# Float32r products of high and low parts in the gated network of a decoder's first block

### Which function is being tuned?

```python
def _L0_attn_ref(x, ...):
    ...
    attn_out = _ln(out @ o_w.T, onorm_w, onorm_b)
    x = x + gamma1 * attn_out
    h2 = _ln(x, ln2_w, ln2_b)
    mlp = jax.nn.silu(h2 @ gate_w.T) * (h2 @ up_w.T) @ down_w.T
    return x + gamma2 * mlp
```

### What was edited?

Each operand of the network's products is split into a high part, the value rounded to float32r, and a low part, the rest, in float32r too. A product is the sum of three float32r products: high x high, low weight x high, high weight x low. ScalarE rounds the weights and GpSimd subtracts, both in the stretch ahead of the network. VectorE writes the network's input a second time in float32r and subtracts, and for each hidden slice adds a copy and a subtraction to its multiplication. The first slice's products with the low part of the input are put behind the second half's output projection. The hidden slices' high and low parts have one set of buffers for both halves, so the second half's first copy waits for the first half's down projection.

```diff
+        self.address = {}
+
         def sb(name, cols, dt=F32):
+            self.address[name] = -(-nc.sbuf_base // 32) * 32
...
+    def rounded(self, name, over, off, cols):
+
+        return self.nc.alloc_sbuf_tensor_at(name, [P, cols], F32R, offset=self.address[over] + 4 * off)
...
-    Wg, Wu, Wd = view(A, 2048, 2, FF), view(A, 4096, 2, FF), view(A, 6144, FC, D)
     cosT, blk = view(Bt, 0, 2, S), view(Bt, 1024, P)
-    hpad = view(Bt, 2048, 2, B, S + 3)
+    hpad = view(Bt, 1152, 2, B, S + 3)
...
-    hid = [at(b, K, FC, S) for b in range(B)]
-    sil = [[at(b, 6 * K + j * S, S) for j in range(2)] for b in range(B)]
+    W_high = [k.rounded(f"mlp_{n}_high", "arena_b", o, 2 * FF) for n, o in (("gate", 4096), ("up", 6144), ("down", 2048))]
+    W_low = [k.rounded(f"mlp_{n}_low", "arena_a", o, 2 * FF) for n, o in (("gate", 2048), ("up", 4096), ("down", 6144))]
+    W_raw = [A[:, o:o + 2 * FF] for o in (2048, 4096, 6144)]
+    h2_high = [view(k.rounded(f"h2_{n}_high", over, o, DC * S), 0, DC, S)
+               for n, (over, o) in enumerate((("arena_b", K), ("work", E + K)))]
+    h2_low = [view(k.rounded(f"h2_{n}_low", "work", n * E, DC * S), 0, DC, S) for n in range(B)]
+    hid_high = view(k.rounded("hidden_high", "work", K, FC * S), 0, FC, S)
+    low_a, low_b = k.rounded("hidden_low_a", "work", 5 * K, 5 * S), k.rounded("hidden_low_b", "work", 15 * K, 3 * S)
+    hid_low = [view(low_a, j * S, S) for j in range(5)] + [view(low_b, j * S, S) for j in range(3)]
+    hid = [view(w, 16 * K + S + j * S, S) for j in range(2)]
+    sil = [view(Bt, j * S, S) for j in range(2)]
...
-    padded, scalars, shifted, x_early = k.signals("pool", 4)
+    padded, scalars, shifted, x_early, mlp_low = k.signals("pool", 5)
+    (mlp_high,) = k.signals("act", 1)
+    h2_top, h2_rest, hid_top, hid_rest = k.signals("dve", 4)
...
@@ -384,33 +401,46 @@
         ln3.var(pe, 0, beats=4)
         ln4.mean(pe, 0, x2_done(1), beats=14)
         ln4.var(pe, 0, beats=6)
-        pe.wait_ge(*mlp_in(1))
+        pe.wait_ge(*mlp_low(4))
         for n in range(B):
             if n == 0:
                 k.beat(k.bank(1), 12)
                 pe.wait_ge(*v_out(2))
-            pe.wait_ge(*ln4.out(n + 1))
+            else:
+                pe.wait_ge(*h2_rest(2 * n + 2))
             for m in range(FC):
                 i = n * FC + m
                 if i >= 2:
                     pe.wait_ge(*silu(i - 1))
-                project(pe, GATE[i % 2], Wg, h2[n], m).then_inc(*gated.up())
+                widen_high(pe, GATE[i % 2], 0, n, m)
+                if i:
+                    widen_low(pe, GATE[i % 2], 0, n, m).then_inc(*gated.up())
                 if i >= 2:
                     pe.wait_ge(*hidden(i - 1))
-                project(pe, UP[i % 2], Wu, h2[n], m).then_inc(*upped.up())
+                widen_high(pe, UP[i % 2], 1, n, m)
+                if i:
+                    widen_low(pe, UP[i % 2], 1, n, m).then_inc(*upped.up())
                 if n == 0:
                     second_half(pe, m)
+                if i == 0:
+                    pe.wait_ge(*h2_rest(2))
+                    widen_low(pe, GATE[0], 0, n, m).then_inc(*gated.up())
+                    widen_low(pe, UP[0], 1, n, m).then_inc(*upped.up())
                 if n and nxt and m == 2:
                     nxt.mean(pe, 0, resid(1))
                 if n and nxt and m == 4:
                     nxt.var(pe, 0)
-            pe.wait_ge(*hidden(FC * n + FC))
+            pe.wait_ge(*mlp_low(6))
             if n:
                 pe.wait_ge(*resid(1))
             for m in range(DC):
                 for kt in range(FC):
-                    mm = pe.matmul(k.bank(m), Wd[:, kt, m * P:(m + 1) * P], hid[n][:, kt, :], start=kt == 0,
-                                   stop=kt == FC - 1)
+                    if m == 0:
+                        pe.wait_ge(*hid_rest(FC * n + kt + 1))
+                    o = kt * D + m * P
+                    pe.matmul(k.bank(m), W_high[2][:, o:o + P], hid_high[:, kt, :], start=kt == 0, stop=False)
+                    pe.matmul(k.bank(m), W_low[2][:, o:o + P], hid_high[:, kt, :], start=False, stop=False)
+                    mm = pe.matmul(k.bank(m), W_high[2][:, o:o + P], hid_low[kt], start=False, stop=kt == FC - 1)
                 mm.then_inc(*downed.up())
         if nxt:
             nxt.mean(pe, 1, resid(2))
@@ -418,6 +448,20 @@
     def enter(pe, what, bank, b):
         for m in range(DC):
             mm = project(pe, bank + m, W[what], xc[b], m)
+        return mm
+
+    def widen_high(pe, bank, which, n, m):
+        for c in range(DC):
+            o = c * FF + m * P
+            if n == 0 and m == 0:
+                pe.wait_ge(*h2_top(c + 1))
+            pe.matmul(k.bank(bank), W_high[which][:, o:o + P], h2_high[n][:, c, :], start=c == 0, stop=False)
+            pe.matmul(k.bank(bank), W_low[which][:, o:o + P], h2_high[n][:, c, :], start=False, stop=False)
+
+    def widen_low(pe, bank, which, n, m):
+        for c in range(DC):
+            o = c * FF + m * P
+            mm = pe.matmul(k.bank(bank), W_high[which][:, o:o + P], h2_low[n][:, c, :], start=False, stop=c == DC - 1)
         return mm
...
         attended(act, 0)
+        act.wait_ge(*mlp_in(1))
+        mlp_split(act, 0)
         ln3.square(act, 0)
         values(act, 1, 2)
         ln3.root(act, 0)
+        mlp_split(act, 1)
+        mlp_split(act, 2)
         ln4.square(act, 0)
         ln4.root(act, 0)
...
                 act.wait_ge(*gated(i + 1))
-                if m >= 2:
+                if i >= 2:
                     act.wait_ge(*hidden(i - 1))
-                act.activation(sil[n][m % 2], k.bank(GATE[i % 2]), ACT.Silu).then_inc(*silu.up())
+                act.activation(sil[m % 2], k.bank(GATE[i % 2]), ACT.Silu).then_inc(*silu.up())
                 if n and nxt and m == 3:
                     nxt.square(act, 0)
         if nxt:
             act.preload_act_table_set(LN_EXP)
             nxt.root(act, 0)
+
+    def mlp_split(act, which):
+        for j in range(2):
+            o = slice(j * FF, (j + 1) * FF)
+            act.activation(W_high[which][:, o], W_raw[which][:, o], ACT.Copy).then_inc(*mlp_high.up())
...
         remember(dve, 1)
-        ln4.scale(dve, 0)
+        h2_enter(dve, 0)
         recall(dve, 1)
+        h2_finish(dve, 0)
+        dve.wait_ge(*x_early(1))
         for n in range(B):
             for m in range(FC):
                 i = n * FC + m
@@ -597,12 +652,36 @@
                     second_half_vector(dve, m)
                 dve.wait_ge(*silu(i + 1))
                 dve.wait_ge(*upped(i + 1))
-                dve.tensor_tensor(hid[n][:, m, :], k.bank(UP[i % 2]), sil[n][m % 2], OP.mult).then_inc(*hidden.up())
+                dve.tensor_tensor(hid[m % 2], k.bank(UP[i % 2]), sil[m % 2], OP.mult).then_inc(*hidden.up())
+                if i == FC:
+                    dve.wait_ge(*downed(DC))
+                dve.wait_ge(*hidden(i + 1))
+                dve.tensor_copy(hid_high[:, m, :], hid[m % 2]).then_inc(*hid_top.up())
+                dve.wait_ge(*hid_top(i + 1))
+                dve.tensor_tensor(hid_low[m], hid[m % 2], hid_high[:, m, :].bitcast(F32), OP.subtract).then_inc(*hid_rest.up())
                 if n and m == 1:
                     close(dve, 0)
                 if n and nxt and m == 3:
                     nxt.centre(dve, 0)
         close(dve, 1)
+
+    def h2_enter(dve, n):
+        dve.wait_ge(*ln4.rooted(n + 1))
+        for c in range(DC):
+            dve.tensor_tensor(h2[n][:, c, :], h2[n][:, c, :], tmp[n], OP.mult).then_inc(*ln4.scaled.up())
+            dve.wait_ge(*ln4.scaled(2 * n + c + 1))
+            dve.tensor_scalar(h2_high[n][:, c, :], h2[n][:, c, :], k.col("L0_attn_ln2_w", c), k.col("L0_attn_ln2_b", c),
+                              OP.mult, OP.add).then_inc(*h2_top.up())
+
+    def h2_finish(dve, n):
+        for c in range(DC):
+            dve.tensor_scalar(h2[n][:, c, :], h2[n][:, c, :], k.col("L0_attn_ln2_w", c), k.col("L0_attn_ln2_b", c),
+                              OP.mult, OP.add).then_inc(*ln4.out.up())
+        for c in range(DC):
+            dve.wait_ge(*ln4.out(2 * n + c + 1))
+            dve.wait_ge(*h2_top(2 * n + c + 1))
+            dve.tensor_tensor(h2_low[n][:, c, :], h2[n][:, c, :], h2_high[n][:, c, :].bitcast(F32),
+                              OP.subtract).then_inc(*h2_rest.up())
...
         if m == 6:
-            ln4.scale(dve, 1)
+            h2_enter(dve, 1)
+            h2_finish(dve, 1)
...
+        for j in range(2):
+            mlp_rest(pool, j)
         for b in range(B):
+            if b:
+                for j in range(2, 6):
+                    mlp_rest(pool, j)
             pool.wait_ge(*x2_done(b + 1))
             pool.tensor_tensor(k.X[:, :, half(b)], k.X[:, :, half(b)], r3[b], OP.add).then_inc(*x_early.up())
+
+    def mlp_rest(pool, j):
+        which, o = j // 2, slice(j % 2 * FF, (j % 2 + 1) * FF)
+        pool.wait_ge(*mlp_high(j + 1))
```

(3 more changed lines are left out.)

### What does the profiler show before the change?

One profiled execution on the slowest core, in us unless ns is written; L12 is line 12 of the kernel. 1 busy time (PEld: TensorE's weight loads), 2 busy tenths in 40 slices (PEclk: granted clock), 3 DMA queues, 4 the chain that ended last, 5 costly groups with the idle time before them and its releaser, 6 DMA issues.

```text
span 1686.7 us, 22273 instructions
## 1 busy us (share of the span) xinstructions
PE 1589.9 (94%) x7467; PEld 814.0 (48%) x7467; DVE 1030.1 (61%) x2136; ACT 903.3 (54%) x1744; POOL 430.4 (26%) x545
## 2 busy tenths in 40 slices
PE   8999998999999899999997999999998999999998
PEld 3344454446666344444334555555343444555446
DVE  7622135573325699999748888888358526555515
ACT  5331324343335587877656778888334745555613
POOL 0000100000000355555304566565120102333300
PEclk9999999999999999999998999999998999999999
DMA  6000100110000000000055321010146110000000
GB/s 241 1 0 0 44 1 1 38 74 1 0 1 20 7 13 10 20 10 26 5 182 191 105 61 30 29 44 16 63 115 195 37 75 30 12 23 12 1 0 25
DMA packets 37159, 74.11 MB, mean 44 GB/s; under 512 B 4475, under 2 KB 23419, under 8 KB 35611
## 3 DMA queue, kind: packets, MB, share of 16 engines
q1 hardware_dynamic: 37046, 72.68, 13.4%
HBM read 55.79 MB, written 16.78 MB: 43 GB/s over the span
## 4 chain that ended last, share of the span: by engine, by line
PE 63%; DVE 7%; ACT 4%; issue 4%; SPq 1%; DMA 1%; POOL 1%; PEldq 0%; PEld 0%; DVEq 0%; POOLq 0%; ACTq 0%
PE ps L2289 6%; PE ps L1873 3%; PE ps L1401 3%; PE ps L1420 3%; PE ps L3208 3%; PE ps L1849 3%; PE ps L1895 3%; PE ps L2278 3%; PE ps L3173 3%; PE ps L3183 3%; PE ps L3228 2%; PE ps L2300 2%; PE ps L1859 2%; PE ps L3201 2%; PE ps L3241 2%
## 5 line engine op out<-in xcount | busy, mean ns | idle before, releaser
L2544 POOL TENSOR_TENSOR work<-work,arena_b 128x512 f32<-128x512 f32 x128 | 168.0, 1315 | 116.4 <-ACT work L2408 116.4
L2498 DVE CUSTOM_DVE_ANT_0 work<-ps,arena_a 128x1024 f32<-128x1024 f32 x128 | 154.6, 1209 | 0.7 <-PE ps L2278 0.7
L2390 ACT ACTIVATE work<-work,small 128x1024 f32<-128x1024 f32 x128 | 146.7, 1146 | 4.7 <-DVE small L2498 4.6
L2289 PE MATMUL ps<-identity,work 128*128 128x128 f32 x1024 | 139.0, 277 | 6.0 <-ACT work L2408 1.8
L2289 PEld LDWEIGHTS ps<-identity,work 128*128 128x128 f32 x1024 | 115.0, 142 | 54.6 <-issue 29.4
L3390 POOL TENSOR_SCALAR ctx_keys<-ctx_keys,small 128x128 f32<-128x128 f32 (+3 forms) x128 | 67.2, 539 | 172.9 <-DVE small L3315 172.9
L2510 DVE TENSOR_TENSOR work<-ps,arena_b 128x512 f32<-128x512 f32 x128 | 87.8, 686 | 32.8 <-PE ps L2289 30.8
L2408 ACT ACTIVATE work<-ps 128x512 f32<-128x512 f32 x128 | 76.3, 596 | 57.6 <-PE ps L2289 54.8
L2065 POOL TENSOR_SCALAR work<-work 128x1024 f32<-128x1024 int32 x64 | 66.7, 1042 | 100.6 <-DVE work L2020 100.1
L2278 PE MATMUL ps<-work 96*128 96x512 bf16 x256 | 79.3, 393 | 13.9 <-DVE small L2498 7.8
L349 PE MATMUL ps<-work,arena_a 128*128 128x512 f32 x192 | 84.6, 593 | 1.8 <-DVE work L246 1.4
(11 more groups left out here) (411 smaller groups left out, 3255.3 us busy)
## 6 DMA issues: line engine op xcount, KB each, us to landing
work<-parts_k_L_xattn SPq DMA_DIRECT2D x14, 384.0 KB, 4.1
arena_a<-in_mask SPq DMA_DIRECT2D x2, 2048.0 KB, 7.7
arena_b<-in_groupT SPq DMA_DIRECT2D x2, 2048.0 KB, 9.4
head_weights<-in_w_L_xattn SPq DMA_DIRECT2D x8, 449.0 KB, 3.2
arena_a<-in_w_l_attn SPq DMA_DIRECT2D x1, 3072.0 KB, 15.3
head_weights<-in_w_L_attn SPq DMA_DIRECT2D x8, 384.0 KB, 3.1
work<-parts_q_L_attn SPq DMA_DIRECT2D x8, 384.0 KB, 4.4
work<-parts_k_L_attn SPq DMA_DIRECT2D x8, 384.0 KB, 4.9
```

The source lines that it names most:

```text
L2289: mm = pe.transpose(t_psum[z][:, kt * P:(kt + 1) * P], prob[i % NP][:, o:o + P], k.iden[:, :])
L2390: act.activation(p, p, ACT.Exp, scale=-1.0, bias=minmax[:, i % 8:i % 8 + 1], accum_out=sums[:, i % 8:i % 8 + 1]).then_inc(*exped.up())
L2498: dve.tensor_tensor_reduce(prob[i % NP], s_psum[i % NS], NEG[:, b, qt, :], -1.0, BIG * 3e8, OP.add, OP.min, minmax[:, i % 8:i % 8 + 1]).th ...
L2544: pool.tensor_tensor(p, p, GT[:, b, 4:8, qt * P:(qt + 1) * P], OP.mult).then_inc(*weighed_pool.up())
```

### What were the times without the change?

| what | value |
|---|---|
| measured time, median of 3 runs | 1690.71 us (1688.71 to 1691.66) |
| the profiled execution, its span | 1686.7 us |
| TensorE matmul busy | 1589.9 us, 94% |
| VectorE busy | 1030.1 us, 61% |
| ScalarE busy | 903.3 us, 54% |
| GpSimd busy | 430.4 us, 26% |
| share of TensorE in the chain that ended last | 63% |
| granted TensorE clock, mean | 0.991 of full speed |

### What happened to the run time?

About level: a run takes 0.24% less time than it did.

The changed kernel takes 1685.51 us (median of 17 runs) against 1689.97 us for the kernel before, a ratio of 0.9976 with a 95% interval of 0.9969 to 0.9984. It is about 4.5 us faster, a quarter of the 16 us that were forecast, and it lies above the range.

A forecast was written before the change was run, and what follows sets the result against it. TensorE was taken to bound the kernel at the gated network; 17.3 us from cheaper products plus 3 us from waits and early start, less 4 us of stalls, gave about 16 us: 1674.5 us, range 1668.5 to 1681.

The forecast's parts named there:

- The weight splits on ScalarE and GpSimd fall into idle time, but for 0 to 1 us at the start: Weights' splitting for the network: hidden in idle time of ScalarE and GpSimd, except perhaps 0 to 1 us at the start.
- A float32 product of 0.86 us becomes three of 0.227 us, 17.3 us less in all: Network's products on TensorE: 96 products go from 82.6 us to 65.3 us, removing 17.3 us.
- The waits ahead of the two down projections go, some 2 us: TensorE ahead of both down projections: waits go because their first seven slices cover VectorE's last split, another 2 us.
- The early start on half of the input: Network's first products: they need only one finished half of the normalised input, gaining about 1 us.
- Stalls of about 4 us behind VectorE's longer slices: TensorE stalls: near 2 us after slice 11, about 1 us at the first half's close, 1 us for its norms.
- VectorE's added work on the input and the hidden slices fits: Inside the network: a hidden slice costs VectorE about 1.84 us beside its product, against 2.72 us on TensorE.
- The outcome named on the other side: float32r matmuls at 0.30 us each, for the clock or the weight loads: Network's products: three cost 0.91 us, 4.8 us more in all, time about 1697 us; chance of slower 0.04.

### Why the prediction missed

The main cause: GpSimd's six subtractions of 128x1024 float32, which split the weights, hold up VectorE's operations with two operands in SBUF. VectorE is on the path to the network's input, so the network starts 7.0 us late, and TensorE, idle for 4.89 us, then begins at a lower clock. So the kernel became 4.5 us faster, where about 16 us were forecast. With the subtractions left out, ScalarE filling their six buffers and all else kept, the kernel took 1675.32 us; with them it took 1685.51 us; and the six subtractions alone, added to the all-float32 kernel, cost 1699.96 - 1690.28 = 9.7 us. About 10 of the 15 us that the change gains without them are lost to them.

- *The weight splits on ScalarE and GpSimd fall into idle time, but for 0 to 1 us at the start.* This step failed. GpSimd was idle there, as the forecast read it, but its work was not free: the two engines take turns, and five groups of VectorE's operations ahead of the network grew by 10.5 us in all. The Trainium skill, "SBUF — State Buffer", section "Who interferes with whom", says that a VectorE instruction with two SBUF inputs contends with a GpSimd instruction that reads SBUF, and that whichever comes second is blocked until the first is done. The trace agrees: a scan of 1.21 us took 3.25 us beside a subtraction, a subtraction of 2.37 us took 3.33 us, and a centring that reads one operand from PSUM took 1.27 us where it takes 1.28 us undisturbed. Against the kernel with the subtractions left out, the first product starts 8.9 us later (81.63 against 72.73 us) and the network takes 1.15 us longer, together 10.05 of the 10.2 us between the two. TensorE's own wait for GpSimd, 1.6 us ahead of 12 short matmuls on an identity matrix, is not what makes the network late: these end at 76.7 us, and TensorE then waits 4.89 us for VectorE. ScalarE's share of the step held: its six roundings of about 1 us each delayed nothing that TensorE waited for.
- *A float32 product of 0.86 us becomes three of 0.227 us, 17.3 us less in all.* Nearly right. A slice's 12 matmuls take 2.80 us, 0.233 us each, so a product is 0.70 us and 96 of them gain 15.4 us, 1.9 us less than forecast.
- *The waits ahead of the two down projections go, some 2 us.* Right: the list of TensorE's waits, which had 1.7 us there, no longer has them. The early start on half of the input, put at 1 us, could be seen only without the subtractions: from the start of VectorE's addition that shifts the second half's keys (52.30, 53.11 and 52.88 us) to the first product it is 20.4 us then, 21.5 us in the kernel before, and 28.8 us in the changed kernel.
- *Stalls of about 4 us behind VectorE's longer slices.* Right in size. Without the subtractions TensorE, beyond its waits in the kernel before, still waits 1.7 us for the second half's square, 1.5 us for the next norm's square and 0.6 us for the close: 3.8 us.
- *VectorE's added work on the input and the hidden slices fits.* Right: with all of it in place, and only GpSimd's subtractions gone, the time was 1675.3 us, beside the 1674.5 us that were forecast. From its first product to the next stage's norm the network then took 159.93 - 72.73 = 87.20 us, against 99.46 us in the kernel before.
- *The outcome named on the other side: float32r matmuls at 0.30 us each, for the clock or the weight loads.* It did not happen as a rate. But a lower clock did cost something: in the stretch from 82.5 to 86 us the granted clock was 0.62, and the float32r matmuls from 83.31 to 85.02 us started about 0.43 us apart. The changed kernel's network takes 169.98 - 81.63 = 88.35 us, 1.15 us longer than the 87.20 us of the one that starts without the idle time.

With the six subtractions moved to VectorE the kernel took 1681.6 us, 6.3 us more than with them left out. The two profiled executions differ by 3.8 us (1680.5 against 1676.7 us), and all of it is there at the network's end (163.74 against 159.93 us): 2.3 us by a later centring on VectorE, behind two subtractions that met a GpSimd addition, and 1.5 us of TensorE's next variance (3.46 against 1.98 us, at a granted clock of 0.80 from 70 to 78 us). The other 2.5 us lie between executions: the one profiled with the subtractions left out is the slowest of four, 1678.02 us with a median of 1675.32 us. No run shows a cause for them.

### What carries over to other kernels?

Before work goes to an idle GpSimd, look at what VectorE does in that stretch: beside VectorE operations with both operands in SBUF, six GpSimd subtractions of about 2.4 us each cost VectorE 10.5 us, 1.75 us apiece. VectorE's centring from PSUM kept its duration beside a subtraction, and GpSimd's addition kept its 2.35 us where VectorE waited, so such stretches are the first to try; no run here moved the subtractions there. And a delay just ahead of a matmul stage was paid twice, in idle time and then in a lower clock: 1.15 us after 4.89 us of idle time, 2.0 us after 7.84 us.

### What did the runs show of the hardware?

Six subtractions on GpSimd stretched VectorE's operations by more (10.5 us) than they take on VectorE undisturbed (6 x 1.22 = 7.3 us): here the busier engine lost by the help. A cast on VectorE with one SBUF operand was held up too: 2.10 us instead of 0.43 us beside GpSimd's addition of 2.38 us, in the middle of the network. TensorE's granted clock was 0.50, the lower level of 1.2 GHz, from 82 to 86 us after 7.84 us of idle time, and 0.62 on average from 82.5 to 86 us after 4.89 us of it.
